# Order of gathers and adds in the expert loop, two buffers of weighed rows, earlier first counts, spread weight loads

**Profile.** The page is one execution under the profiler, slowest core; times in us unless marked ns, Lnnn a source line. Parts: engine busy times, 40 slices in busy tenths (PEclk is TensorE's granted clock), DMA queues, the critical chain, the costliest instruction groups (busy, mean ns, idle before and its releaser), DMA issues.

```text
span 732.8 us, 9481 instructions
## 1 busy us (share of the span) xinstructions
PE 490.8 (67%) x3081; PEld 457.6 (62%) x3081; DVE 319.6 (44%) x729; ACT 274.7 (37%) x525; POOL 253.3 (35%) x313
## 2 busy tenths in 40 slices
PE   8887832386667777767766666677677766666664
PEld 5676622185666666666666666666666666666664
DVE  2168799263334334434443333343344434433331
ACT  2545410163334344334433333343444343333332
POOL 8137552323222222233333323222322333333222
PEclk8768555698777778888888877777788888888776
DMA  6347685722211111111212221111111122112211
GB/s 189 121 141 242 224 289 185 274 91 32 42 29 29 29 29 29 29 29 29 36 29 36 35 37 29 30 29 29 29 29 29 29 30 37 34 29 36 37 30 31
DMA packets 31078, 50.12 MB, mean 68 GB/s; under 512 B 3452, under 2 KB 25553, under 8 KB 30033
## 3 DMA queue, kind: packets, MB, share of 16 engines
q0 software_dynamic: 13440, 19.19, 16.0%
q1 hardware_dynamic: 16359, 29.84, 11.9%
q10 hardware_dynamic: 1258, 0.84, 0.4%
HBM read 32.16 MB, written 17.70 MB: 68 GB/s over the span
## 4 chain that ended last, share of the span: by engine, by line
PE 33%; DMA 31%; POOL 9%; issue 7%; ACT 2%; ACTq 0%; POOLq 0%; DVE 0%; SPq 0%; DVEq 0%
PE Y L1093 17%; DMA out_rows<-y,idx 14%; DMA xt<-xn_rows,idx 13%; PE GT L1072 12%; POOL out_rows L493 7%; PE XT L1063 5%; DMA raw<-in_weights 4%; ACT y L631 2%; POOL xt L485 1%; ACTq L631 0%; POOLq L56 0%; DVE gu L899 0%; ACT gu L608 0%; ACT hid L621 0%; ACTq L630 0%
## 5 line engine op out<-in xcount | busy, mean ns | idle before, releaser
L493 POOL DMA_INDIRECT out_rows<-y,idx x68 | 109.1, 1604 | 388.0 <-ACT y L631 350.8
L1072 PE MATMUL GT<-xtT,gu 128*128 128x256 f32 x828 | 155.1, 354 | 6.7 <-SPq L355 6.3
L1063 PE MATMUL XT<-ident,xt 128*128 128x128 f32 x140 | 38.1, 426 | 180.7 <-DMA xt<-xn_rows,idx 180.7
L1072 PEld LDWEIGHTS GT<-xtT,gu 128*128 128x128 f32 x828 | 144.1, 260 | 7.3 <-issue 6.7
L1063 PEld LDWEIGHTS XT<-ident,xt 128*128 128x128 f32 x140 | 24.8, 214 | 187.2 <-issue 176.1
L899 DVE TENSOR_TENSOR gu<-raw,gu 128x1024 fp32r<-128x1024 f32 x70 | 85.8, 1226 | 104.0 <-ACT gu L608 101.8
L1093 PE MATMUL Y<-dn,hT 128*128 128x256 f32 x816 | 127.4, 323 | 0.0
L1093 PEld LDWEIGHTS Y<-dn,hT 128*128 128x128 f32 x816 | 127.4, 239 | 0.0
L899 DVE TENSOR_TENSOR xtT<-XT,xtT 128x512 fp32r<-128x512 f32 x36 | 24.9, 691 | 220.2 <-ACT xtT L616 220.2
L616 ACT CAST xtT<-XT 128x512 fp32r<-128x512 f32 x36 | 21.1, 587 | 251.5 <-PE XT L1063 246.6
L1072 PE MATMUL UP<-xtT,gu 128*128 128x256 f32 x828 | 110.5, 283 | 0.0
(11 more groups left out here) (152 smaller groups left out, 375.0 us busy)
## 6 DMA issues: line engine op xcount, KB each, us to landing
raw<-in_weights SPq DMA_DIRECT2D x8, 1536.0 KB
xn_rows<-pay SPq DMA_DIRECT2D x8, 528.0 KB, 3.2
xTg<-in_xT SPq DMA_DIRECT2D x8, 512.0 KB, 5.9
xg<-in_x SPq DMA_DIRECT2D x8, 512.0 KB, 5.0
out_rows<-xg SPq DMA_DIRECT2D x8, 512.0 KB, 3.5
xt<-xn_rows,idx POOLq DMA_INDIRECT x74, 2.8
out_rows<-y,idx POOLq DMA_INDIRECT x68
kr<-in_ctx_rows SPq DMA_DIRECT2D x1, 308.0 KB
```

The lines of the kernel that those rows point to most:

```text
L493: gp.indirect_dma_start(out=out, out_offset=bass.IndirectOffsetOnAxis(ap=idx[:, 2 * j + t:2 * j + t + 1], axis=0), in_=y[:, t, :], in_offs ...
L1063: last = nc.tensor.transpose(XT[:, c, t * P:(t + 1) * P], xt[:, 2 * s + t, c * P:(c + 1) * P], ident[:])
L1072: last = mm(bank[:, h * PT:(h + 1) * PT], gu[:, pw, q, c, w, h * P:(h + 1) * P], xtT[:, b, px, c], start=(c == 0 and n == 0), stop=(c == D ...
```

**Old kernel.**

| | before |
|---|---|
| median of 3 runs | 729.41 us (729.19 to 733.24) |
| profiled execution | 734.98 us, span 732.8 us |
| mean granted TensorE clock, share of full speed | 0.774 |
| TensorE matmul busy | 490.8 us (67%) |
| VectorE busy | 319.6 us (44%) |
| ScalarE busy | 274.7 us (37%) |
| GpSimd busy | 253.3 us (35%) |
| adds by indirect DMA, count and mean of one on GpSimd | 68, 1604 ns |
| gathers by indirect DMA, count and mean of one on GpSimd | 74, 1092 ns |

**Computes.**

```python
logits = xf @ router_w.T                      # xf: layer-normed rows, N = 4096, DIM = 256, E = 8
top_w, top_i = lax.top_k(softmax(logits), 2)
top_w = top_w / sum(top_w)
g = einsum('nd,ehd->neh', xf, w_gate)         # HID = 512
u = einsum('nd,ehd->neh', xf, w_up)
y = einsum('neh,edh->ned', silu(g) * u, w_down)
x = x + tanh(g_ffn) * einsum('ned,ne->nd', y, combine)
```

**Change tried.** The two gathers of a pair stand in front of the pair's two adds; the weighed rows `y` have two buffers; the counts that stand for "pair -1 is done" are given at the start of the sync queue and no longer behind the weight loads; the weights are loaded in halves, only expert 0 during the first part, and experts from 3 on only once the first three pairs are gathered; ScalarE reads the expert number of the pair after the next ahead of the weighing, and loads its function table at the start of the second part.

```diff
-        y = sb("y", [P, 2, D])
+        y = sb("y", [P, 2, 2, D])
-        Y_ADDED0 = 16 * 2
+        Y_ADDED0 = 16 * 4
...
+            def load_half(e, h):
+                sp.dma_start(raw[:, e, h * HW:(h + 1) * HW], weights[e, :, h]).then_inc(raw_loaded, 16)
             def load_weights(e):
                 if e > 0:
-                    sp.wait_ge(raw_loaded, 16 * e)
-                sp.dma_start(raw[:, e], weights[e].rearrange("p h n -> p (h n)")).then_inc(raw_loaded, 16)
+                    sp.wait_ge(raw_loaded, 32 * e)
+                for h in range(HALVES):
+                    load_half(e, h)
...
+            sp.sem_inc(silu_ready, SILU0)
+            sp.sem_inc(hid_ready, HID0)
+            sp.sem_inc(hid_low, LOW0)
+            sp.sem_inc(down_ready, DOWN0)
+            sp.sem_inc(y_ready, Y_READY0)
             sp.wait_ge(kr_zeroed, 1)
...
-                if GROUPS // 2 <= k < GROUPS - 1:
-                    load_weights(k - GROUPS // 2)
+                if GROUPS // 2 <= k < GROUPS // 2 + HALVES:
+                    load_half(0, k - GROUPS // 2)
             store_xn(GROUPS - 1)
-            for e in range(GROUPS // 2 - 1, NE):
+            for e in range(1, NE):
+                if e == 3:
+                    for s in range(AHEAD):
+                        sp.wait_ge(tile_loaded[s], 32)
                 load_weights(e)
-            sp.sem_inc(silu_ready, SILU0)
-            sp.sem_inc(hid_ready, HID0)
-            sp.sem_inc(hid_low, LOW0)
-            sp.sem_inc(down_ready, DOWN0)
-            sp.sem_inc(y_ready, Y_READY0)
...
-                    in_=y[:, t, :], in_offset=None, compute_op=ALU.add).then_inc(y_added, 16)
+                    in_=y[:, j % 2, t, :], in_offset=None, compute_op=ALU.add).then_inc(y_added, 16)
...
             for j in range(LEAST):
                 for t in range(2):
+                    gather(j + AHEAD, t)
+                for t in range(2):
                     add(j, t)
-                    gather(j + AHEAD, t)
...
             def rest(j):
                 if j < PAIRS:
                     with pool.If(used > j):
+                        if j + AHEAD < PAIRS:
+                            for t in range(2):
+                                gather(j + AHEAD, t)
                         for t in range(2):
                             add(j, t)
-                            if j + AHEAD < PAIRS:
-                                gather(j + AHEAD, t)
...
             def weigh(j, s, e):
                 for t in range(2):
-                    act.wait_ge(y_added, 32 * j + 16 * t - 16 + Y_ADDED0)
+                    act.wait_ge(y_added, 32 * j + 16 * t - 48 + Y_ADDED0)
                     act.wait_ge(down_ready, 2 * j + t + 1 + DOWN0)
-                    nc.scalar.mul(y[:, t], Y[:, t, 0:D], xt[:, 2 * s + t, bass.ds(e + CW, 1)]).then_inc(y_ready, 1)
+                    nc.scalar.mul(y[:, s % 2, t], Y[:, t, 0:D], xt[:, 2 * s + t, bass.ds(e + CW, 1)]).then_inc(y_ready, 1)
+            nc.scalar.preload_act_table_set("silu_and_others")
...
-            def turn(j, s, i, e=None, behind=2):
-                if e is None:
-                    e = weights_of(j)
-                e1 = None
+            def turn(j, s, i, known=None, behind=2):
+                e, e1 = known or (weights_of(j), weights_of(j + 1) if behind > 0 else None)
+                e2 = None
                 if behind > 0:
-                    e1 = weights_of(j + 1)
-                    act.wait_ge(raw_loaded, 16 * e1 + 16)
+                    act.wait_ge(raw_loaded, 32 * e1 + 32)
...
+                if behind > 1 and s < XR - 1:
+                    e2 = weights_of(j + 2)
                 weigh(j, s, e)
-                return e1
+                return (e1, e2) if e2 is not None else None
```

More of the change, by code:

```diff
@@ L628, in weigh @@
                 for t in range(2):
-                    act.wait_ge(y_added, 32 * j + 16 * t - 16 + Y_ADDED0)
+                    act.wait_ge(y_added, 32 * j + 16 * t - 48 + Y_ADDED0)
                     act.wait_ge(down_ready, 2 * j + t + 1 + DOWN0)
-                    nc.scalar.mul(y[:, t], Y[:, t, 0:D], xt[:, 2 * s + t, bass.ds(e + CW, 1)]).then_inc(y_ready, 1)
+                    nc.scalar.mul(y[:, s % 2, t], Y[:, t, 0:D], xt[:, 2 * s + t, bass.ds(e + CW, 1)]).then_inc(y_ready, 1)
+            nc.scalar.preload_act_table_set("silu_and_others")
             act.wait_ge(tables_ready, 1)
             e = act.value_load(pair_expert[0:1, 0:1], min_val=0, max_val=NE - 1)
-            act.wait_ge(raw_loaded, 16 * e + 16)
+            act.wait_ge(raw_loaded, 32 * e + 32)
             act.sem_inc(passed_act)
```

**Predicted.** The prediction took a ring of waits, 17.0 us a pair, to bound the expert loop. Cutting it to 10 us over 33 steps saves 231 us, early counts 5 us: 729 - 236 = 493 us, 8 in 10 between 468 and 528.

**Outcome.** New time over old: 0.633, so faster.

| | before | after |
|---|---|---|
| median | 731.33 us (729.19 to 738.29, 4 runs) | 468.95 us (461.46 to 473.56, 4 runs) |
| ratio, 95% interval | | 0.633 (0.6237 to 0.6423) |
| profiled execution | 734.98 us, span 732.8 us | 471.97 us, span 469.8 us |

The four executions after are 471.97, 465.92, 461.46 and 473.56 us; the ratio compares the two at the higher mean granted TensorE clock (0.898 and 0.917 of full speed, against 0.888 and 0.891), 465.92 and 461.46 us, which is about 463 us. That is 30 us under the forecast of 493 us and 5 us under the low end of its range.

The account below looks back on a forecast made before the run.

Parts of the forecast that it names:

- a ring of waits: Expert loop before the change: waits, not any engine's work, set 17.0 us a pair; gathers ahead of adds cut this.
- the gathers then land nearly a period before TensorE needs them: Expert loop: moved ahead of the adds, both gathers wait only for the weighing of a pair already done, so land early.
- the second buffer of the weighed rows keeps ScalarE from waiting: Expert loop: two buffers of weighed rows were to spare ScalarE waits for adds; no separate size given.
- TensorE is the next limit with GpSimd close behind: Expert loop after the change: TensorE at 9.9 us a pair closest to the limit, GpSimd at 8.5 to 10.8 us.
- 8.5 to 10.8 us a pair: GpSimd in the loop: two adds, 8.2 us, plus what of two gathers, about 1.1 us each, is not hidden.
- VectorE was put at 7 us: Expert loop: VectorE and ScalarE were each taken to have about 7 us of work a pair.
- 10 us a pair: Estimated period of the expert loop after the change, from TensorE's 5.8, 3.0 and about 1.1 us, 9.9 us together.
- The 1.1 us of the transposes: TensorE's transposes of a gathered pair in the expert loop, counted as about 1.1 us of its 9.9 us a pair.
- the spread weight loads count for nothing: Weight loads spread out, and experts read ahead, were counted as 0 us, since neither lies on the ring of waits.
- 5 us from the counts given at once: Early counts remove TensorE's 6.3 us wait for the sync queue, of which 5 us were counted as gain.
- 468 us as the low end, called 9.3 us a pair: Low end of the 8-in-10 range for the whole kernel, said to match a loop period of 9.3 us a pair.
- 231 were forecast: Gain in the expert loop: 33 steps between its 34 pairs, each 7.0 us shorter, 231 us.

**Why the forecast had the main mechanism right and the size too small.**

The main cause of the gain is the order of GpSimd's instructions. With both gathers of a pair put ahead of its adds and nothing else changed, the kernel took 470.06 us, 0.641 of the time before (0.636 to 0.6457), and its loop fell from 562.6 to 303.0 us; with everything but that order it took 726.32 us and its loop 566.9 us.

- *That the loop of before is a ring of waits (add lands, second add, second gather, transposes, matmuls, weighing), 17.0 us a pair, and that the order cuts it:* right, by both of those runs.
- *That the gathers then land nearly a period before TensorE needs them:* wrong. TensorE transposes a pair while the pair two ahead of it is still being worked on, and the gathers stand behind both adds of the pair before. The second gather of a pair starts 4.6 to 5.1 us before its transposes with the weight loads put back, and in the changed kernel 2.9 to 3.0 us for 16 pairs, which is the distance at which TensorE waited for it in the kernel before. There GpSimd's gathers set the pace, and not TensorE.
- *That the second buffer of the weighed rows keeps ScalarE from waiting:* it has no part in the gain. With order and buffer the loop took 302.5 us, with the order alone 303.0 us.
- *That TensorE is the next limit with GpSimd close behind:* right where GpSimd has not been thrown back, and close even there. With 0.96 us of matmuls added per pair the loop rose to 10.1 us a pair and GpSimd waited for the weighing. With 0.96 us taken away it did not fall: GpSimd led, at 9.6 us a pair, TensorE waited for gathers, and the kernel took 483.79 us, more than the changed kernel. GpSimd's two adds and two gathers were put at 8.5 to 10.8 us a pair (the parts named, 8.2 us and two of 1.1 us, give 10.4 us at most); in the run with fewer matmuls they took 8.8 us in a pair in which hardly anything was held up. VectorE was put at 7 us and off the limit; its work is 6.7 us a pair, but it lengthens GpSimd's instructions that start inside some of its operations.
- *10 us a pair:* this is the step that failed. The sum was four groups of 1.44 us, 3.04 us and 1.1 us. The 1.1 us of the transposes are those of a stretch in which TensorE had just waited and its granted clock, which has the two levels 1.2 and 2.4 GHz, averaged 0.8 of full speed. The same trace has the transposes at 0.60 us in a stretch without such a wait, with the clock at 1.00 (timeline of the kernel before, 114 to 200 us):

```profile
153.16 0.60 PE L1063 MATMUL XT<-ident,xt 128*128 128x128 f32 x4
...
168.65 1.11 PE L1063 MATMUL XT<-ident,xt 128*128 128x128 f32 x4 [5.65 <-DMA xt<-xn_rows,idx]
```

The 3.04 us included the end of a pipelined group; from start to start the second layer takes 2.88 us. In the loop of the changed kernel the clock is 1.00 of full speed from 200 to 455 us, and by starts the transposes add 0.43 us: 9.08 us a pair, measured. The Trainium skill, "Trainium Kernel Development and Optimization", section "Performance Expectations", says that matmul busy time is a poor measure of the distance to the roofline and the busy share of weight loads a better one; here both stood at 99 to 100% in 200 to 300 us, and the added matmuls lengthened the loop by their whole 0.96 us a pair.

- *That the spread weight loads count for nothing, as they do not lie on the ring:* wrong. They are issued up to 170 us, into the first pairs; in one of these the adds lie 6.4 us apart in place of 4.2 us, GpSimd, which has little slack in the new loop, falls behind, and TensorE waits. With the loads back at their old places the loop took 301.7 us in place of 309.6 us. So the late loads take back most of the 8.6 us that the earlier start gives.
- *5 us from the counts given at once:* the start from the row list to the first weighing shortened by 8.6 us (29.3 to 20.7 us). In the trace the 6.3 us wait of TensorE for the sync queue is gone and the first gather lands earlier beside fewer weight loads. With the weight loads put back the start still shortened by 6.7 us, to 22.6 us; no run parts the early counts from the function table and the expert numbers read ahead. The end of the kernel, from the last weighing, was 2.0 us shorter.
- *468 us as the low end, called 9.3 us a pair:* 33 steps of 9.3 us give 470 us with the rest of the sum (and 11 us a pair 526 us, not 528). The loop in the profiled execution did not go below it, at 9.4 us a step. The time did, by what the start and the end gave beyond the 5 us, and because the two executions that the ratio compares, 465.92 and 461.46 us, are 6.1 and 10.5 us shorter than the profiled one, 471.97 us.

Two errors worked against each other: 0.9 us a pair too much for TensorE, 30 us over 33 steps, and nothing for the late weight loads, which cost 7.9 us. In the profiled executions 253.0 us of the 263.0 us came from the loop (231 were forecast), 8.6 from its start, 2.0 from the end, less 0.6 for a later row list (5 were forecast for these together). So of the 30 us between 493 and about 463 us, 22 us lie in the loop and 5 us at its ends; the other 3 us are differences between executions.

**What to carry to other kernels.**

In a queue that runs in order, put what others wait for (loads for later tiles) ahead of what waits itself (the store or add of the present tile): here one swap, and nothing else, was worth 260 us. For the floor behind a cut ring take the distances from start to start in a stretch where the engine does not wait and its clock is full; durations, and rows from just behind a wait, gave 10 us for what is 9.08 us. Once two engines stand within some tenths of a microsecond of each other, what throws one of them back costs time (here late weight loads, 7.9 us), and easing the other alone can make the kernel slower. An engine off the limit counts too, where its operations lengthen the limiting engine's instructions.

**What the runs showed of the hardware that was not expected.**

- GpSimd's indirect DMA instructions last longer when they start inside a VectorE operation whose operands all lie in SBUF. In 200 to 440 us of the eight traces, 226 adds and gathers start while VectorE takes low parts from tiles in SBUF (`gu<-raw,gu`, `dn<-raw,dn`, `hT<-hid,hT`). The 501 others start while it is idle or, with few exceptions, reads PSUM; their adds take 1.57 to 1.64 us, their gathers 0.98 to 1.03 us. The 226 are, all but three, longer by what is left of that operation less 0.1 us, to within 0.15 us, and up to 1.1 us. It is a pattern of traces; no run moved VectorE's work by itself.
- Fewer matmuls made the kernel slower: 483.79 us with 8 fewer of 76 matmuls per pair (48 of the first layer, 24 of the second, 4 transposes), against about 463 us. GpSimd's adds took 1791 ns on average in place of 1628 ns; 15 of 50 started inside VectorE's `gu<-raw,gu`, where none did in the changed kernel.
- The first part is shorter in most traces in which TensorE's granted clock is higher: the row list was ready at 122.0 us where the clock of the first 60 us averaged 0.83 of full speed, at 126.0 to 129.5 us with 0.74 to 0.77, and at 132.4 and 137.0 us with 0.63. Within these groups the order does not follow the clock, and no run set it.
- With late direct weight loads on the sync queue the adds of GpSimd's queue landed later: 6.4 us from one add to the next in place of 4.2 us in one pair, of which 1.5 us are a longer wait for the landing. The other 0.8 us are a longer add, which starts inside VectorE's `gu<-raw,gu`.
